# Attention loads issued one at a time at even distances instead of in groups

## What was changed

Four things move; no bytes or computation are added. In the scores phase the five value pairs are issued at steps 6, 10, 15, 20, 25 (before: 3, 7, 11, 15, 19) and the four residual tiles at steps 8, 13, 18, 23 (before: 22, 24, 25, 26). In the values phase the eight query halves are issued singly at steps 1, 4, 7, ... 22 (before: in pairs at 8, 10, 12, 14), and the four first key pairs together at step 23 (before: one each at steps 4 to 7). In the first such block, the wait for the stores of values and for the projections moves from step 3 to 6, and the one for the spread maximum from step 18 to 8. At the end, ScalarE issues the last residual tiles 2 and 3 between its copies at the last position, tile 0 behind them, and tile 1 after a first values step of the last block; two loads of x1 wait for other values steps than before.

```diff
-            def load_q(b, c):
+            def load_q(b, c, parts=(0, 1)):
                 if b > 0:
                     e.wait_ge(sp_mm, NPS * b)
-                for dst, src in ((qs_hi, qh_scr), (qs_lo, ql_scr)):
+                for i in parts:
+                    dst, src = ((qs_hi, qh_scr), (qs_lo, ql_scr))[i]
...
+            V_AT, OX_AT = (6, 10, 15, 20, 25), (8, 13, 18, 23)
+            Q_AT = (1, 4, 7, 10, 13, 16, 19, 22)
...
-                    if b == 1 and r == 3:
+                    if b == 1 and r == V_AT[0]:
                         e.wait_ge(v_out, 64 * NST)
                         e.wait_ge(pr_mm, NSLOT * NST)
...
-                    if b >= 1 and r % 4 == 3 and r < 20:
-                        load_v(4 * NPR * (b - 1) + r // 4)
-                    if b == 1 and r == 18:
+                    if b >= 1 and r in V_AT:
+                        load_v(4 * NPR * (b - 1) + V_AT.index(r))
+                    if b == 1 and r == OX_AT[0]:
                         e.wait_ge(mr_mm, 1)
-                    if b >= 1 and r in (22, 24, 25, 26):
-                        load_ox(b - 1, (22, 24, 25, 26).index(r))
+                    if b >= 1 and r in OX_AT:
+                        load_ox(b - 1, OX_AT.index(r))
...
-                        if pos == 1 and b + 1 < NST:
-                            load_k(NPS * (b + 1) + c)
-                        if pos in (2, 3) and c % 2 == 0 and b + 1 < NST:
-                            load_q(b + 1, 2 * (pos - 2) + c // 2)
+                        i = 4 * pos + c
+                        if i in Q_AT and b + 1 < NST:
+                            load_q(b + 1, Q_AT.index(i) // 2, (Q_AT.index(i) % 2,))
+                        if i == 4 * NPR - VRING and b + 1 < NST:
+                            for k in range(KRING):
+                                load_k(NPS * (b + 1) + k)
...
                 for dp in range(4):
+                    if pos == NPR - 1 and dp in (1, 3):
+                        load_last_ox(2 + dp // 2)
                     dst = ph_c[:, pos, 2 * dp:2 * dp + 2, :]
...
-                    e.wait_ge(av_mm, NPV * (NST - 1) + 2)
+                    e.wait_ge(av_use, 3 * NPR * (NST - 1) + (3, 5)[t])
...
-            for j in (2, 3, 0, 1):
-                load_last_ox(j)
+            load_last_ox(0)
+            e.wait_ge(av_use, 3 * NPR * (NST - 1) + 1)
+            load_last_ox(1)
             load_first_x1(0)
             load_first_x1(1)
```

More of the change, by code:

```diff
@@ L1152, in _, with load_last_ox @@
                 scores_act(b)
+            def load_last_ox(j):
+                e.wait_ge(x1_out[j], 16 * (NST - 1))
+                e.wait_ge(mv2_ok, NSUB * (NST - 2) + (2, 3, 0, 1).index(j) + 1)
+                t0 = S - TA + j * 128
+                e.dma_start(out=ob[j][:, :], in_=x_h[B - 1, t0:t0 + 128, :]).then_inc(x_in[j], 16)
             for dp in range(SPS):
@@ L1168, in _ @@
                                ).then_inc(fh_ok, 1)
[L1170 to L1174, removed]
             def load_first_x1(t):
```

## What the kernel has to compute

```python
def attn(x, Wqkv, bqkv, Wproj, bproj, gamma):
    qkv = x @ Wqkv + bqkv
    q, k, v = jnp.split(qkv, 3, axis=-1)
    attn = jnp.einsum('bqd,bkd->bqk', q, k) / math.sqrt(d)
    attn = attn * _decay_mask(L, gamma, x.dtype)[None, :, :]   # gamma**(i-j) in blocks of 128, 1 elsewhere
    attn = jax.nn.softmax(attn, axis=-1)
    return jnp.einsum('bqk,bkd->bqd', attn, v) @ Wproj + bproj

def ffn(x, w_gate, w_up, w_down):          # weights scaled by 1/127
    gate = jnp.einsum('bsd,hd->bsh', x, wg)
    up = jnp.einsum('bsd,hd->bsh', x, wu)
    return jnp.einsum('bsh,dh->bsd', silu(gate) * up, wd)

x = x + attn(layernorm(x), ...)
x = x + ffn(layernorm(x), ...)
```

## The kernel as it stood

| what | before |
|---|---|
| time, median of 3 runs (lowest to highest) | 3997.75 us (3986.21 to 4007.37) |
| profiled execution: its own time / span of its slowest core | 3993.13 us / 3991.6 us |
| spans of the eight cores | 3966.7 to 3991.6 us |
| granted TensorE clock, cores | 0.991 to 0.994 |
| TensorE matmul busy | 3879.6 us (97%) |
| VectorE / ScalarE / GpSimd busy | 60% / 29% / 41% |
| DMA, mean over the span | 199 GB/s, 792.88 MB |

### Profiler output for the unedited kernel

The page is one execution under the profiler, slowest core; times in us unless marked ns, Lnnn a source line. Parts: engine busy times, 40 slices in busy tenths (PEclk is TensorE's granted clock), DMA queues, the critical chain, the costliest instruction groups (busy, mean ns, idle before and its releaser), DMA issues.

```text
span 3991.6 us, 72946 instructions; the slowest of 8 cores (3966.7 to 3991.6 us)
## 1 busy us (share of the span) xinstructions
PE 3879.6 (97%) x26172; PEld 2563.1 (64%) x26172; DVE 2380.8 (60%) x3054; ACT 1142.1 (29%) x1652; POOL 1624.0 (41%) x1350
## 2 busy tenths in 40 slices
PE   8979999998999999999999999999999999999999
PEld 3434444446757657567564877868586867768585
DVE  4477787753646447456475765657465655656463
ACT  3224334431212112112031332324232323324241
POOL 0046665550426236155173442515152433525152
PEclk9989999998999999999999999999999999999999
DMA  6787777787778787786778755556464655556563
GB/s 171 164 202 201 202 196 210 195 149 230 214 236 238 244 256 215 252 265 220 247 212 257 219 167 182 173 175 188 158 204 153 204 162 184 176 175 184 163 189 116
DMA packets 419943, 792.88 MB, mean 199 GB/s; under 512 B 47875, under 2 KB 148739, under 8 KB 419588
## 3 DMA queue, kind: packets, MB, share of 16 engines
q1 hardware_dynamic: 402308, 742.58, 61.2%
q0 software_dynamic: 11520, 24.65, 4.7%
q10 hardware_dynamic: 5760, 20.97, 1.4%
HBM read 663.76 MB, written 154.68 MB: 205 GB/s over the span
## 4 chain that ended last, share of the span: by engine, by line
PE 75%; DMA 7%; POOL 6%; issue 5%; ACT 3%; DVE 2%; SPq 2%; DVEq 0%; POOLq 0%; ACTq 0%
PE ps L2156 29%; PE ps L2181 15%; PE ps L2039 11%; PE ps L1972 6%; PE ps L2093 6%; PE ps L2110 4%; DMA vb_lo<-vl_scr 3%; PE ps L1873 2%; POOL psm L858 2%; POOL p_lo L878 1%; POOL psm L860 1%; DMA fbuf<-wffn 1%; DMA cq_scr<-cq 1%; PE ps L1903 1%; PE ps L2009 1%
## 5 line engine op out<-in xcount | busy, mean ns | idle before, releaser
L2156 PE MATMUL ps<-xf_hi,wgu 128*128 128x256 bf16 x5376 | 1174.2, 273 | 0.0
L2156 PE MATMUL ps<-xf_lo,wgu 128*128 128x256 f16 x5376 | 1174.2, 273 | 0.0
L1779 DVE TENSOR_TENSOR cb<-cb,ps 128x512 f32<-128x512 f32 x768 | 493.2, 682 | 301.4 <-PE ps L2156 301.0
L2156 PEld LDWEIGHTS ps<-xf_lo,wgu 128*128 128x128 bf16 x5376 | 526.0, 98 | 61.9
L2156 PEld LDWEIGHTS ps<-xf_hi,wgu 128*128 128x128 bf16 x5376 | 526.1, 98 | 61.5
L931 POOL TENSOR_TENSOR hsum<-h 128x256 f32<-128x256 f32 x288 | 201.2, 726 | 885.4 <-DVE h L1789 885.4
L1972 PE MATMUL ps<-qs_hi,kb_hi 128*128 128x256 bf16 x1792 | 492.4, 275 | 25.4 <-DMA kb_lo<-kl_scr 12.2
L2181 PE MATMUL ps<-wdb,hf_hi 128*128 128x512 bf16 x1344 | 509.4, 379 | 0.0
L2181 PE MATMUL ps<-wdb,hf_lo 128*128 128x512 bf16 x1344 | 509.4, 379 | 0.0
L1972 PE MATMUL ps<-qs_lo,kb_hi 128*128 128x256 f16 x1792 | 492.4, 275 | 0.0
L1972 PE MATMUL ps<-qs_hi,kb_lo 128*128 128x256 bf16 x1792 | 492.3, 275 | 0.0
(11 more groups left out here) (201 smaller groups left out, 5788.9 us busy)
## 6 DMA issues: line engine op xcount, KB each, us to landing
wgu<-wgu_scr SPq DMA_DIRECT2D x672, 256.0 KB, 2.7
wdb<-wd_scr SPq DMA_DIRECT2D x168, 512.0 KB, 3.9
kb_hi<-kh_scr SPq DMA_DIRECT2D x224, 256.0 KB, 4.0
kb_lo<-kl_scr SPq DMA_DIRECT2D x224, 256.0 KB, 5.3
vb_hi<-vh_scr SPq DMA_DIRECT2D x219, 256.0 KB, 5.2
vb_lo<-vl_scr SPq DMA_DIRECT2D x219, 256.0 KB, 6.7
xsA<-x SPq DMA_DIRECT2D x32, 512.0 KB, 8.0
x_scr<-ob SPq DMA_DIRECT2D x32, 512.0 KB, 5.3
```

Source lines behind the costliest of these rows:

```text
L1779: e.tensor_tensor(cb[:, cs], cb[:, cs], BANKS[bank % NBANK], op).then_inc(gu_v, 1)
L2156: ins = e.matmul(BANKS[b % NBANK][:, m * TH:(m + 1) * TH], wgu[slot][:, m * 512 + c * 128:m * 512 + (c + 1) * 128], x[:, x0:x0 + TH], star ...
```

## A guess before measuring

TensorE, busy 97% of the span, was taken to set the end, so only its idle time could be won: 18 us of values waits, 3 of keys and about 1 at a store, 22 us off 3997.75, giving 3976 us (3955 to 3998).

## Measured

Faster: a run takes 0.92% less time than it did.

The kernel with the change took 3960.54 us (median of 4 runs, 3958.85 to 3964.3) against 3997.75 us before. The ratio is 0.9908, with a 95% interval of 0.9879 to 0.9936: 37 us faster. Run once more beside the experiments, on another set of runs, it gave 0.9902 (0.9873 to 0.9931). In some executions the cores of one die, or of both, run at a lower granted clock (down to 0.81 instead of 0.99) and take longer; the times and ratios here are from the others. The profiled execution took 3960.11 us, with a span of 3958.6 us on its slowest core, 33.0 us less than before; the spans of its eight cores lie between 3943.8 and 3958.6 us.

The account below looks back on a forecast made before the run.

Parts of the forecast that it names:

- The main cause: Middle of the values phase: key pairs and query halves on top of values fill the DMA engines, so values matmuls wait.
- The wait for values: Attention, values matmuls: of 23.6 us waited for loads, 18 us would be taken back.
- The wait for keys: Attention, scores matmuls: of 5.9 us waited for loads, 3 us would be taken back by sharing out the dense end.
- The first value load behind a store: First value load: it no longer waits for a store two steps old, which gives about 1 us.
- the stretch that the prediction read: Inside one block, 1771 to 1791 us: DMA share 1.01 and 1.03, TensorE busy 7.61 and 9.26 of 10 us.
- The rival: Scores phases: residual load at step 8 holds up keys, 3 us in six blocks, values gain halved, near 4007 us; slower 0.07.
- The last loads, given nothing: End, ScalarE's queue: last x loads move earlier, but the copies behind them have slack, so no gain was counted.

## Looking back

### Why the prediction was right

The forecast was 3976 us, in a range of 3955 to 3998 us, with even odds on a gain of over 0.5%; 3960.5 us was measured, 0.92% faster. The direction and the cause held; the gain was put at 22 us and was 37 us, so the terms of the sum were too small and one was missing.

**The main cause.** TensorE waited for value tiles, because in the middle of each values phase keys and queries were loaded on top of them and asked for more bytes than the DMA engines move. Before, the four first key pairs were issued at steps 4 to 7 of each values phase and the queries in pairs at steps 8 to 14. With a value pair in every step that asks for 1.05 MB in 2.6 us where there are keys, some 400 GB/s, and nearly as much where there are queries (0.98 MB); the trace showed DMA engines full at 339 to 378 GB/s and TensorE busy only 7.6 of 10 us. The prediction read this stretch as the cause, and it was. With the queries spread and the keys behind the last value, and nothing else changed, the kernel took 0.9944 of the time before (0.9922 to 0.9965), and the wait for values fell from 24.6 to 4.7 us as a mean of the cores. With the queries in their old place but a seventh of their bytes it took 0.9936: the bytes in that stretch are the cause, not how the issues are grouped. With only the keys put behind the last value the wait was 9.1 us, with only the queries spread 16.4 us; the keys were the larger half.

The Trainium skill, in "DMA: Bandwidth & Descriptors", section "Where 436 GB/s comes from", gives about 358 GB/s as the limit of HBM for one core and 435 GB/s as that of the ports. The trace agrees in the main: full stretches of the values phases moved 313 to 378 GB/s, around the lower of the two, in places above it, and never near the upper. By that page's lower figure too, an estimate, the 400 GB/s asked for could not be had.

**The wait for values: 18 us taken back, forecast.** Measured were 21.3 us on the slowest cores (27.6 to 6.3 us) and 18.9 us as a mean of the cores. The forecast left a quarter of the 23.6 us in the middle phases in place; in fact all of it went. What remains, 6.3 us, is in the last values phase (2080 to 2125 us), and before there were 4.3 us of such waits from 2110 to 2165 us.

**The wait for keys: 3 us, forecast.** Measured were 4.8 us on the slowest cores and 3.0 us as a mean. The size is partly luck: the forecast had it from residual tiles and values sharing out the scores phases, but 2.3 us of it, on the slowest cores and in the mean, lie from 1035 to 1115 us, behind the store of the next paragraph.

**The first value load behind a store: 1 us, forecast.** This was mis-sized. In the first block with values to load, SyncE stood 5.0 us for a store of values that had been issued one step before (the prediction says two). The keys behind it in the queue came late, TensorE was busy 6.62 of 10 us, and its granted clock was 0.73 there. With the store waited for three steps later, the stretch from the first scores matmul to the first values matmul was 183.2 us instead of 189.3 us on the slowest cores, and 3.5 us shorter as a mean. Behind the store the wait for keys is 2.3 us shorter and the clock costs 3.4 us less; both are counted in the terms before and after this one, too.

**What the sum left out.** The prediction counted idle time only. But a pause can also cost clock: before, from 1040 us to the feed-forward, the granted clock fell in four places behind a pause, to 0.73 in one stretch of 10 us and to 0.83 to 0.87 in the others, and the matmuls there took longer. That cost 8.5 us on the slowest core before and 1.7 us after, 6.8 us less. It doesn't follow every pause: in the stretch that the prediction read, with TensorE busy 7.6 and 9.3 of 10 us, the clock stayed at 1.00. TensorE's busy time fell by 11.0 us on the slowest core (3879.6 to 3868.6 us) and by 7.8 us as a mean; as a mean of the cores, the clock in the attention is 3.6 us of it. The rest is likely the end of a matmul that nothing overlaps at each pause, some 4 us for 23 fewer waits, an estimate. Most of what the forecast lacked is here: 11.0 us, beside 3.3 us more of values and 0.8 us more of keys and store together (4.8 against 3 and 1). With these the 22 us become 37.1 us on the slowest cores, of which some 4 us were lost again, mostly in the projections. The Trainium skill, in "TensorE: Matmul & The Clock Gate", section "HAM oscillation — how this bites in real kernels", tells of the same: a wait for a DMA throttles the array, and what follows starts at the lower clock. The trace agrees, with its 0.73 and 0.87 behind such waits.

**The rival.** The strongest way to a slower kernel was that a residual load at step 8, standing in the same queue, would hold up the keys while its buffer's store finished. It did not come: from 1100 to 2080 us TensorE waited 0.6 us for keys after the change, against 2.5 us before (1110 to 2110 us), and from 1100 to 2190 us SyncE's own waits show none for a store of a residual tile to land.

**The last loads, given nothing.** The last residual loads on ScalarE's queue were thought to be worth nothing. This held within the noise: without that part the change took 0.9902 of the time before, and with it 0.9902, each within 0.3%. That the copies behind them have slack, the reason given, was not looked at.

**The slowest core.** The forecast spoke of one core; the time is that of the slowest of eight. Over all compared executions the average core took 3980.3 to 3982.6 us before and 3950.7 to 3952.0 us after, 28 to 32 us less; the rest of the 37 us is that the slowest core is nearer to the average, 8 us behind it instead of 16. With the queries alone spread the mean span of the cores fell by 11 us, but the slowest core still waited 23.7 us for values, and the time was 0.9988 of before. The part on the scores phases (values, residual tiles and the wait for the store moved there) gave 0.9991 (0.9960 to 1.0022) alone. With the part on the values phases, which gave 0.9944 alone, the two gave 0.9902: 2 to 5 us less on the average core and 8 to 10 us on the slowest. Why one core waits more than another wasn't shown.

### What to carry to other kernels

A mean rate says little: before, the attention moved 212 to 265 GB/s in each slice of the page, far under the 378 GB/s that one stretch of 10 us reached, and still TensorE was busy only 16.9 us of 20 us in one place of a values phase. Cut a phase into short stretches and look for a DMA share of 1 beside one of 0; then move what is needed late behind what is needed soon, until the share is even. Look in the queue for a wait that stands right behind what it waits for: moving one such wait by three steps came with 3.5 us less up to the first values phase, as a mean of the cores. Count the clock too where TensorE pauses, and look at all cores, since half a cure may help most of them and not the slowest.

### What the runs showed of the hardware that was not expected

- The granted clock fell behind pauses of only a few us: busy 6.86 of 10 us in one stretch, then a granted clock of 0.87 and 0.96 in the next two. It didn't behind others like them: busy 7.61 and 9.26 of 10 us, then 10.00, all at a granted clock of 1.00.
- A full stretch did not always stall TensorE: with five value pairs in the ring TensorE was busy all through 16 us at a DMA share of 1.01 and 1.05 (313 and 347 GB/s), where the query loads behind were cut to a seventh of their bytes.
- Cores of one chip with the same program differ much in how long they wait for the same loads: with the queries alone spread, 8.6 us on one and 25.0 us on another.
